# Gram triangle of 64 features: transposes two lots ahead of the products, and the last turn inside TensorE's loop

## The chip, the cores and the metric

One core of a Trainium2 chip. The metric is device time of one launch in microseconds (us), a median over runs. TensorE is called PE here, VectorE DVE, ScalarE ACT, GpSimd POOL, and the engine that issues the transfers SP.

## The reference

The input is a float32 tensor `x` of 2048 samples, 64 features and 128 dimensions. For each sample the products of all pairs of features are formed, and the part above the diagonal is kept, 2016 values a sample:

```
def _L0_rec_ref(dense_features):
    ...
    gram = jnp.einsum('bfd,bgd->bfg', dense_features, dense_features)
    return gram[:, _IU, _JU]
```

The input has 67.1 MB, the output 16.5 MB.

## The kernel before

**Tiling.** The 2048 samples are 16 sets of 128 (SETS). A set has two halves (HALVES, index `e`), and a half has four lots (QUADS, index `q`), so a set has 8 lots (LOTS), numbered 0 to 7. A lot is 16 samples of 64 features: 1024 rows of 128 values, 512 KB, loaded by one transfer (L133) into one of the eight places of `x_rows`.

**PE.** `flip` (L167) turns a lot by 8 transposes of 128x128 (L177) into two banks of `flip_ps`. That tile is a ring of four banks (RING), which are two lots. Before each bank it waits until ACT has copied out what lay there (L174), before each lot until the lot has landed (L169). `gram(s, e)` (L180) forms the products of one half from `x_flipped`: 128 matmuls with 63 columns into `wide_ps` (L187), then 128 with 31 columns into `narrow_ps` (L194). It waits at L182 until the four lots of its half are in `x_flipped`, at L183 and L190 until the products before were moved out.

**The order on PE** (L199 to L208). The four lots 0 to 3 of set 0 are turned; then 15 passes of a hardware loop (`Fori`, L201), each with the transposes of lots 4 to 7, the products of half 0, the transposes of lots 0 to 3 of the next set, the products of half 1. The last set's three parts stand behind the loop as code of their own: transposes of lots 4 to 7, products of half 0, products of half 1. The order is written by hand; nothing plans it.

**ACT.** `flip_out` (L212) copies the turned lots to `x_flipped`: the first two lots of a group of four by banks (128x512 each), the other two in one copy each (128x1024). `narrow_out` (L224) copies `narrow_ps` to `columns`. `body` (L233) has the order. At the end ACT packs 14 of the last corner's rows (L245).

**DVE.** `wide_out` (L250) copies `wide_ps` to `columns` (L257). `corner_and_rows` (L271) turns the corner (L278), which only came from the wide products, and then the rows of the narrow ones, and `squares` (L285) turns the rest of the wide ones, all into `triangles` or `corner`. `body` (L291) has for set s: `wide_out` of half 0, `corner_and_rows` of set s-1, `wide_out` of half 1, `squares` of set s-1. Set 15's own follow behind the loop (L302, L303). `corner_and_rows` waits for the store of two sets earlier (L277).

**POOL** packs the turned corner into `triangles` (L122).

**SP** has one queue. For each lot n in turn it waits until PE has turned it and then loads lot n + 8 to the same place (L149, L150). Behind lot 7 of set s it stores set s-2 (L151 to L153). The last three sets' stores follow (L154 to L161).

Of the kernel before, what the change touches and what calls it, by code (L numbers as in the profile page):

```python
# [5 lines left out]
def build_gram_triangle(nc, x, out):  # L6
# [4 lines left out]
    P = 128  # L11
# [4 lines left out]
    QUADS = P // HALF  # L16


    SETS = B // P
    HALVES = 2  # L20
    LOT = HALF // HALVES
    FLIPS = LOT * F // P
    LOTS = HALVES * QUADS
    BANK = 512
    PER_BANK = BANK // P
    BANKS = FLIPS // PER_BANK
    RING = 2 * BANKS
    HALF_BANKS = QUADS * BANKS
    SET_BANKS = HALVES * HALF_BANKS
# [9 lines left out]
    x_lots = x.rearrange("(s q e b) f d -> s e q (b f) d", q=QUADS, e=HALVES, b=LOT)\  # L39
# [4 lines left out]
    with ctx:  # L44
        def sb(name, shape):
            return ctx.enter_context(nc.sbuf_tensor(name, shape, fp32))

        def ps(name, shape):
            return ctx.enter_context(nc.psum_tensor(name, shape, fp32))

        def sem(name):
            return ctx.enter_context(nc.semaphore(name))

        x_rows = sb("x_rows", [P, LOTS, FLIPS, D])
# [4 lines left out]
        ident = sb("ident", [P, P])  # L59
        flip_ps = ps("flip_ps", [P, RING * BANK])  # L60
# [5 lines left out]
        x_loaded = [sem(f"x_loaded{i}") for i in range(LOTS)]  # L66
        flip_in_psum = sem("flip_in_psum")
# [5 lines left out]
        narrow_moved = sem("narrow_moved")  # L73
# [20 lines left out]
        def last(s):  # L94
            return isinstance(s, int) and s == SETS - 1

        CORNERS = NARROW
        SQUARES = HALF // 2

# [29 lines left out]
        @block.sync  # L129
        def _(sp):  # L130
            def load(n):
                s, e, q = n // LOTS, n // QUADS % HALVES, n % QUADS
                sp.dma_start(x_rows[:, n % LOTS], x_lots[s, e, q]).then_inc(x_loaded[n % LOTS], 16)  # L133

            def store(s, a, b):
                sp.dma_start(out_sets[s][:, a:b], triangles[s % 2][:, PAD + a:PAD + b]).then_inc(stored[s % 2], 16)

            def store_set(s):
                sp.wait_ge(squares_done, (s + 1) * SQUARES)
                sp.wait_ge(corner_packed, s + 1)  # L140
                store(s, 0, TRI)

            for n in range(LOTS):
                load(n)
            for n in range(SETS * LOTS):
                s, e, q = n // LOTS, n // QUADS % HALVES, n % QUADS
                if n + LOTS < SETS * LOTS:

                    sp.wait_ge(flip_in_psum, (n + 1) * BANKS)  # L149
                    load(n + LOTS)  # L150
                if e == 1 and q == 3 and s >= 2:  # L151

                    store_set(s - 2)  # L153
            store_set(SETS - 2)  # L154
            sp.wait_ge(squares_done, (SETS - 1) * SQUARES + SQUARES // 2)
            store(SETS - 1, 0, row_start[HALF // 2])
            sp.wait_ge(squares_done, SETS * SQUARES)
            store(SETS - 1, row_start[HALF // 2], row_start[HALF])
            sp.wait_ge(corner_packed, SETS)
            sp.wait_ge(long_packed, 1)  # L160
            store(SETS - 1, row_start[HALF], TRI)  # L161
            for i in range(2):
                sp.wait_ge(stored[i], 16 * (SETS // 2 + (LAST_PARTS - 1 if i else 0)))

        @block.tensor
        def _(pe):
            def flip(s, e):  # L167
                for q in range(QUADS):
                    pe.wait_ge(x_loaded[e * QUADS + q], (s + 1) * 16)  # L169
                    for i in range(BANKS):  # L170
                        n = (e * QUADS + q) * BANKS + i
                        if not (first(s) and n < RING):

                            pe.wait_ge(flip_in_sbuf, s * SET_BANKS + (n - RING + 1))  # L174
                        for j in range(i * PER_BANK, (i + 1) * PER_BANK):
                            at = (n % RING * PER_BANK + j % PER_BANK) * P
                            t = pe.transpose(flip_ps[:, at:at + P], x_rows[:, e * QUADS + q, j, :], ident[:, :])  # L177
                        t.then_inc(flip_in_psum, 1)

            def gram(s, e):  # L180
                at = x_flipped[:, e].rearrange("d q (b f) -> d q b f", f=F)
                pe.wait_ge(flip_in_sbuf, s * SET_BANKS + (e + 1) * HALF_BANKS)  # L182
                pe.wait_ge(wide_moved, s * HALVES + (e + 1))  # L183
                for p in range(LOT):
                    for q in range(QUADS):
                        rows = at[:, q, p, :]
                        m = pe.matmul(wide_ps[q * HALF:(q + 1) * HALF, p * F:p * F + WIDE],  # L187
                                      rows[:, HALF:], rows[:, :WIDE], start=True, stop=True)
                m.then_inc(wide_in_psum, 1)
                pe.wait_ge(narrow_moved, s * HALVES + (e + 1))  # L190
                for p in range(LOT):
                    for q in range(QUADS):
                        rows = at[:, q, p, :]
                        m = pe.matmul(narrow_ps[q * HALF:(q + 1) * HALF, p * HALF:p * HALF + NARROW],  # L194
                                      rows[:, :HALF], rows[:, :NARROW], start=True, stop=True)
                m.then_inc(narrow_in_psum, 1)


            pe.wait_ge(ident_ready, 1)  # L199
            flip(0, 0)  # L200
            with pe.Fori(0, SETS - 1) as s:  # L201
                flip(s, 1)
                gram(s, 0)
                flip(s + 1, 0)
                gram(s, 1)
            flip(SETS - 1, 1)
            gram(SETS - 1, 0)
            gram(SETS - 1, 1)  # L208

        @block.scalar  # L210
        def _(act):
            def flip_out(s, e):  # L212

                for q in range(QUADS):
                    for a, b in ((0, 1), (1, 2)) if q < 2 else ((0, 2),):
                        n = (e * QUADS + q) * BANKS + b
                        act.wait_ge(flip_in_psum, s * SET_BANKS + n)

                        flips = slice(a * PER_BANK, b * PER_BANK)
                        rows = x_flipped[:, e, q].rearrange("d (p j) -> d p j", j=FLIPS)  # L220
                        lot = flip_ps[:, :].rearrange("d (l j p) -> d l p j", j=FLIPS, p=P)[:, q % 2]
                        act.activation(rows[:, :, flips], lot[:, :, flips], ACT.Copy).then_inc(flip_in_sbuf, b - a)  # L222

            def narrow_out(s, parity, e):  # L224
                act.wait_ge(narrow_in_psum, s * HALVES + (e + 1))
                if e == 0 and not (isinstance(s, int) and s < 2):

                    act.wait_ge(squares_done, (s - 1) * SQUARES)
                to = columns[parity][:, :NARROW, e * LOT:(e + 1) * LOT]
                products = narrow_ps[:, :].rearrange("r (k c) -> r c k", c=HALF)[:, :NARROW, :]  # L230
                act.activation(to, products, ACT.Copy).then_inc(narrow_moved, 1)  # L231

            def body(s, parity):  # L233
                flip_out(s, 1)
                narrow_out(s, parity, 0)
                if not last(s):
                    flip_out(s + 1, 0)
                narrow_out(s, parity, 1)

            flip_out(0, 0)  # L240
            over_sets(act, body)
            act.wait_ge(corner_turned, SETS)
            act.wait_ge(stored[1], 16 * (SETS // 2 - 1))
            for c in range(HALF, LONG):
                m = act.activation(*packed(1, c), ACT.Copy)  # L245
            m.then_inc(long_packed, 1)

        @block.vector
        def _(dve):
# [20 lines left out]

            def corner_and_rows(s, parity):  # L271
                dve.wait_ge(wide_moved, (s + 1) * HALVES + 1)
                dve.wait_ge(narrow_moved, (s + 1) * HALVES + 1)
                if not (isinstance(s, int) and s < 2):

                    dve.wait_ge(corner_packed, s - 1)
                    dve.wait_ge(stored[parity], (s - parity) * (16 // 2))  # L277
                dve.transpose(corner[parity][:, :, :], columns[parity][:, NARROW + HALF:, :]).then_inc(corner_turned, 1)  # L278
                for n in range(0, NARROW - 1, 2):
                    turn(parity, n, n + 1, place(n, False), place(n + 1, False))  # L280
                n = NARROW - 1
                dve.transpose(triangles[parity][:, place(n, False):place(n, False) + HALF], columns[parity][:, n, :])\  # L282
                    .then_inc(rows_turned, 1)
# [35 lines left out]
```

## Time and profile before

| | us |
|---|---|
| median of 3 runs | 257.22 |
| lowest and highest | 256.44, 259.04 |
| the profiled execution | 256.88 |
| its span, first to last instruction | 255.1 |
| PE busy | 221.2 |
| PE weight loads busy | 212.2 |
| ACT busy | 150.2 |
| DVE busy | 121.5 |
| POOL busy | 67.4 |

The profiled execution took 1.8 us more than its span, and the median of the runs is 0.34 us above it. The mean granted clock of PE was 0.964 of full speed. The busy times say which engine is fullest; where the end is set is told by the chain of waits, and by the order of time at the start, in one pass of the loop and at the end.

### The profile page before, as it was taken

How to read it: one execution, taken by the hardware profiler on the slowest of the kernel's cores; microseconds unless marked ns; L12 is line 12 of the kernel's file. 1: busy time of each engine (PE TensorE's matmuls, PEld its weight loads, DVE VectorE, ACT ScalarE, POOL GpSimd, SP SyncE). 2: the span in 40 equal slices, each digit the busy share in tenths (PEclk: the TensorE clock that was granted, in tenths of full speed). 3: DMA queues.
4: the chain of work that ended last, by engine and by line, in shares of the span. 5: the costliest groups of instructions: out<-in, count | busy, mean ns of one | idle time of the engine just before them, and what ended most of it. 6: DMA issues, size and time to landing. Idle time of an engine off the chain costs nothing.

```text
span 255.1 us, 20607 instructions
## 1 busy us (share of the span) xinstructions
PE 221.2 (87%) x9216; PEld 212.2 (83%) x9216; DVE 121.5 (48%) x562; ACT 150.2 (59%) x239; POOL 67.4 (26%) x488
## 2 busy tenths in 40 slices
PE   3957569999999999999999999999999999999410
PEld 3857569899998999999999999999999999998410
DVE  0010012636465656546363636565655546464584
ACT  3833326667776666666666677766666666666020
POOL 1000000606051422415060606051332406060611
PEclk9997959999999999999999999999999999999985
DMA  7997808889999999999999999999999999964034
GB/s 261 419 409 261 298 8 275 278 297 353 397 362 404 361 411 353 416 330 418 345 414 374 358 399 380 397 370 409 344 411 349 415 324 417 363 268 168 4 163 166
DMA packets 21041, 83.85 MB, mean 329 GB/s; under 512 B 2336, under 2 KB 2464, under 8 KB 21024
## 3 DMA queue, kind: packets, MB, share of 16 engines
q1 hardware_dynamic: 21024, 83.63, 86.8%
q8 instruction: 9, 0.15, 0.2%
q14 instruction: 8, 0.07, 0.1%
HBM read 67.11 MB, written 16.52 MB: 328 GB/s over the span
## 4 chain that ended last, share of the span: by engine, by line
PE 83%; issue 8%; DMA 4%; DVE 2%; SPq 1%; DVEq 0%
PE flip_ps L177 45%; PE wide_ps L187 24%; PE narrow_ps L194 14%; DMA x_rows<-x_dram 4%; DVE triangles L269 2%; SPq L133 1%; DVE corner L278 0%; DVEq L44 0%; DVE triangles L282 0%
## 5 line engine op out<-in xcount | busy, mean ns | idle before, releaser
L222 ACT ACTIVATE x_flipped<-flip_ps 128x512 f32<-128x512 f32 (+1 forms) x192 | 129.0, 743 | 18.7 <-PE flip_ps L177 18.4
L177 PE MATMUL flip_ps<-ident,x_rows 128*128 128x128 f32 x1024 | 123.8, 281 | 9.6 <-DMA x_rows<-x_dram 4.7
L177 PEld LDWEIGHTS flip_ps<-ident,x_rows 128*128 128x128 f32 x1024 | 115.9, 144 | 12.6 <-issue 10.9
L122 POOL COPY triangles<-corner 128x10 f32<-128x10 f32 (+30 forms) x482 | 66.7, 196 | 181.6 <-DVE corner L278 181.6
L257 DVE COPY columns<-wide_ps 128x1008 f32<-128x1008 f32 x32 | 38.6, 1207 | 128.4 <-PE wide_ps L187 128.4
L187 PE MATMUL wide_ps<-x_flipped 128*32 128x63 f32 x4096 | 63.4, 219 | 4.7 <-issue 4.7
L187 PEld LDWEIGHTS wide_ps<-x_flipped 128*32 128x32 f32 x4096 | 58.0, 110 | 10.2 <-issue 10.2
L269 DVE STREAM_TRANSPOSE triangles<-columns 128x64 f32<-128x64 f32 x496 | 65.7, 205 | 0.0
L231 ACT ACTIVATE columns<-narrow_ps 128x496 f32<-128x496 f32 x32 | 18.7, 584 | 78.3 <-PE narrow_ps L194 78.3
L194 PE MATMUL narrow_ps<-x_flipped 128*32 128x31 f32 x4096 | 43.2, 198 | 10.0 <-issue 10.0
L194 PEld LDWEIGHTS narrow_ps<-x_flipped 128*32 128x32 f32 x4096 | 40.8, 110 | 10.5 <-issue 10.5
L278 DVE STREAM_TRANSPOSE corner<-columns 128x992 f32<-128x992 f32 x16 | 19.2, 1202 | 0.9 <-issue 0.9
L282 DVE STREAM_TRANSPOSE triangles<-columns 128x32 f32<-128x32 f32 x16 | 2.7, 171 | 0.0
L245 ACT ACTIVATE triangles<-corner 128x31 f32<-128x31 f32 (+13 forms) x14 | 1.7, 209 | 1.3 <-DVE corner L278 1.3
L222 ACT ACT_TABLE_LOAD x1 | 1.3, 1283 | 0.7 <-PEq L313 0.7
L299 DVE MEMSET triangles<- 128x32 f32 x1 | 0.1, 85 | 0.8 <-PEq L313 0.8
L112 POOL TENSOR_SCALAR_AFFINE_SELECT ident<-ident 128x128 f32<-128x128 f32 x1 | 0.3, 292 | 0.2 <-POOL ident L110 0.2
L110 POOL MEMSET ident<- 128x128 f32 x1 | 0.2, 204 | 0.3 <-POOLq L313 0.3
L313 POOL MEMSET const-float32-0.0<- 128x1 f32 x1 | 0.1, 98 | 0.2 <-issue 0.2
L313 POOL MEMSET const-bfloat16-1.0<- 128x1 bf16 x1 | 0.1, 102 | 0.0
L313 POOL MEMSET const-uint8-127<- 128x1 uint8 x1 | 0.1, 102 | 0.0
L313 POOL MEMSET const-float32-1.0<- 128x1 f32 x1 | 0.1, 98 | 0.0
(1 smaller groups left out, 0.1 us busy)
## 6 DMA issues: line engine op xcount, KB each, us to landing
x_rows<-x_dram SPq DMA_DIRECT2D x128, 512.0 KB, 7.8
out_dram<-triangles SPq DMA_DIRECT2D x15, 1008.0 KB, 10.6
out_dram<-triangles SPq DMA_DIRECT2D x1, 444.0 KB, 2.5
out_dram<-triangles SPq DMA_DIRECT2D x1, 316.0 KB, 2.3
out_dram<-triangles SPq DMA_DIRECT2D x1, 248.0 KB, 2.5
```

Source lines behind the costliest of these rows:

```text
L122: m = pool.tensor_copy(*packed(parity, c))
L133: sp.dma_start(x_rows[:, n % LOTS], x_lots[s, e, q]).then_inc(x_loaded[n % LOTS], 16)
L177: t = pe.transpose(flip_ps[:, at:at + P], x_rows[:, e * QUADS + q, j, :], ident[:, :])
L187: m = pe.matmul(wide_ps[q * HALF:(q + 1) * HALF, p * F:p * F + WIDE], rows[:, HALF:], rows[:, :WIDE], start=True, stop=True)
L194: m = pe.matmul(narrow_ps[q * HALF:(q + 1) * HALF, p * HALF:p * HALF + NARROW], rows[:, :HALF], rows[:, :NARROW], start=True, stop=True)
L222: act.activation(rows[:, :, flips], lot[:, :, flips], ACT.Copy).then_inc(flip_in_sbuf, b - a)
L231: act.activation(to, products, ACT.Copy).then_inc(narrow_moved, 1)
L245: m = act.activation(*packed(1, c), ACT.Copy)
L257: dve.tensor_copy(to, products).then_inc(wide_moved, 1)
L269: return dve.transpose(to, rows)
L278: dve.transpose(corner[parity][:, :, :], columns[parity][:, NARROW + HALF:, :]).then_inc(corner_turned, 1)
L282: dve.transpose(triangles[parity][:, place(n, False):place(n, False) + HALF], columns[parity][:, n, :])\
```

## The change

PE turns three lots ahead of the loop in place of four. A pass of the loop has the transposes of lots 3 to 5, the products of half 0, the transposes of lots 6 and 7 and of lots 0 and 1 of the next set, the products of half 1, and the transposes of lot 2 of the next set. The loop has 16 passes, and nothing follows it. So the last pass turns lots 0, 1 and 2 of a set 16 that doesn't exist. For these SP loads 64 KB each (the first of the eight slices, from the last set's data) so that PE's wait for a landed lot is met; nothing reads what they give. ACT copies lots 0 and 1 of it out, not lot 2. ACT's order follows PE's: the first two lots behind products by banks, the other two whole. On DVE the wait for the narrow products moves from ahead of the corner's transpose to behind it.

```diff
+        BEYOND = 3
...
                     sp.wait_ge(flip_in_psum, (n + 1) * BANKS)
                     load(n + LOTS)
+                elif n % LOTS < BEYOND:
+
+                    sp.wait_ge(flip_in_psum, (n + 1) * BANKS)
+                    sp.dma_start(x_rows[:, n % LOTS, 0, :], x_lots[s, e, q][:, 0, :]).then_inc(x_loaded[n % LOTS], 16)
...
-            def flip(s, e):
-                for q in range(QUADS):
-                    pe.wait_ge(x_loaded[e * QUADS + q], (s + 1) * 16)
+            def flip(s, lots):
+                for l in lots:
+                    pe.wait_ge(x_loaded[l], (s + 1) * 16)
...
             pe.wait_ge(ident_ready, 1)
-            flip(0, 0)
-            with pe.Fori(0, SETS - 1) as s:
-                flip(s, 1)
+            flip(0, range(0, 3))
+            with pe.Fori(0, SETS) as s:
+                flip(s, range(3, 6))
                 gram(s, 0)
-                flip(s + 1, 0)
+                flip(s, range(6, 8))
+                flip(s + 1, range(0, 2))
                 gram(s, 1)
-            flip(SETS - 1, 1)
-            gram(SETS - 1, 0)
-            gram(SETS - 1, 1)
+                flip(s + 1, range(2, 3))
...
-            def flip_out(s, e):
-
-                for q in range(QUADS):
-                    for a, b in ((0, 1), (1, 2)) if q < 2 else ((0, 2),):
-                        n = (e * QUADS + q) * BANKS + b
-                        act.wait_ge(flip_in_psum, s * SET_BANKS + n)
+            def flip_out(s, lots, one_by_one):
+                for l in lots:
+                    e, q = l // QUADS, l % QUADS
+
+                    for a, b in ((0, 1), (1, 2)) if one_by_one else ((0, 2),):
+                        act.wait_ge(flip_in_psum, s * SET_BANKS + (l * BANKS + b))
...
             def body(s, parity):
-                flip_out(s, 1)
+                flip_out(s, range(2, 4), True)
+                flip_out(s, range(4, 6), False)
                 narrow_out(s, parity, 0)
-                if not last(s):
-                    flip_out(s + 1, 0)
+                flip_out(s, range(6, 8), True)
+                flip_out(s + 1, range(0, 2), False)
                 narrow_out(s, parity, 1)
 
-            flip_out(0, 0)
+            flip_out(0, range(0, 2), True)
...
                 dve.wait_ge(wide_moved, (s + 1) * HALVES + 1)
-                dve.wait_ge(narrow_moved, (s + 1) * HALVES + 1)
...
                 dve.transpose(corner[parity][:, :, :], columns[parity][:, NARROW + HALF:, :]).then_inc(corner_turned, 1)
+                dve.wait_ge(narrow_moved, (s + 1) * HALVES + 1)
```

## Rows read from the trace of the kernel before

**Rows 1.** The page, the chain that ended last, by engine and by line

```profile
PE 83%; issue 8%; DMA 4%; DVE 2%; SPq 1%; DVEq 0%
```

**Rows 2.** The chain in order of time (start us, us, what), two turns mid-run

```profile
91.94 0.31 issue
92.25 3.71 PE flip_ps L177 x32
95.96 1.90 PE wide_ps L187 x128
97.86 1.12 PE narrow_ps L194 x79
98.97 3.64 PE flip_ps L177 x32
102.62 1.90 PE wide_ps L187 x128
```

**Rows 3.** Waits of PE, 40 to 230 us (total, times, longest), and the chain where the loop is left

```profile
PE flip_ps L177 <- issue: 4.3, 13, 0.5
...
228.94 0.09 issue
229.02 3.69 PE flip_ps L177 x32
```

**Rows 4.** Timeline of the end (start, us, line, operation, count, [idle before])

```profile
229.02 3.69 PE L177 MATMUL flip_ps<-ident,x_rows 128*128 128x128 f32 x32
237.35 0.63 PE L194 MATMUL narrow_ps<-x_flipped 128*32 128x31 f32 x48 [2.02 <-issue]
237.84 1.30 PE L187 MATMUL wide_ps<-x_flipped 128*32 128x63 f32 x79
241.18 0.88 PE L187 MATMUL wide_ps<-x_flipped 128*32 128x63 f32 x49 [2.04 <-issue]
241.87 0.89 PE L194 MATMUL narrow_ps<-x_flipped 128*32 128x31 f32 x79
242.12 1.21 DVE L257 COPY columns<-wide_ps 128x1008 f32<-128x1008 f32 x1 [3.13 <-PE wide_ps L187]
243.24 2.13 DVE L269 STREAM_TRANSPOSE triangles<-columns 128x64 f32<-128x64 f32 x16
244.91 0.63 PE L194 MATMUL narrow_ps<-x_flipped 128*32 128x31 f32 x49 [2.16 <-issue]
245.59 0.58 ACT L231 ACTIVATE columns<-narrow_ps 128x496 f32<-128x496 f32 x1 [6.98 <-PE narrow_ps L194]
246.26 1.21 DVE L278 STREAM_TRANSPOSE corner<-columns 128x992 f32<-128x992 f32 x1 [0.88 <-issue]
```

**Rows 5.** The page, DMA queues: packets, MB, share of 16 engines

```profile
q8 instruction: 9, 0.15, 0.2%
```

**Rows 6.** The chain in order of time, the first pass

```profile
14.64 1.90 PE wide_ps L187 x128
16.73 4.00 issue
21.83 5.23 PE flip_ps L177 x32
28.83 2.66 issue
33.36 1.86 issue
35.88 5.07 PE flip_ps L177 x32
```

**Rows 7.** Timeline of the start, lots 4 and 5, then lot 7

```profile
10.12 2.01 PE L177 MATMUL flip_ps<-ident,x_rows 128*128 128x128 f32 x16 [0.30 <-ACT x_flipped L222]
13.55 1.09 PE L177 MATMUL flip_ps<-ident,x_rows 128*128 128x128 f32 x8 [0.19 <-DMA x_rows<-x_dram]
```

**Rows 8.** Stretches: us, PE PEld DVE ACT POOL busy, clock, DMA share, GB/s

```profile
15.00:20.00 5.00, 1.73 (x136) 1.63 (x126) 1.21 (x1) 0.77 (x1) 0.00 (x0) 1.00 1.03 408
35.00:40.00 5.00, 4.55 (x38) 4.42 (x38) 0.00 (x0) 2.88 (x5) 0.00 (x0) 0.63 0.22 63
201.85:215.55 13.70, 13.39 (x577) 12.90 (x577) 7.58 (x36) 9.18 (x15) 4.29 (x31) 1.00 0.98 374
```

**Rows 9.** Loads issued from 65.9 and from 203.0 us: starts, then issue to landing

```profile
L133 SPq DMA_DIRECT2D x_rows<-x_dram x8: 327/328/328, 65.9 to 75.2; - x8
DMA to landing us min/median/max: 5.3/7.3/8.3
...
L133 SPq DMA_DIRECT2D x_rows<-x_dram x8: 327/328/328, 203.0 to 212.2; - x8
DMA to landing us min/median/max: 7.1/8.9/10.3
```

**Rows 10.** The same of the last four loads

```profile
L133 SPq DMA_DIRECT2D x_rows<-x_dram x4: 328/328/328, 216.7 to 219.3; - x4
DMA to landing us min/median/max: 7.2/8.0/8.6
```

**Rows 11.** Stores issued from 206.0 to 219.7 us, issue to landing

```profile
DMA to landing us min/median/max: 11.5/11.5/11.6
```

More of the change, by code:

```diff
@@ L166, in _ @@
         def _(pe):
-            def flip(s, e):
-                for q in range(QUADS):
-                    pe.wait_ge(x_loaded[e * QUADS + q], (s + 1) * 16)
+            def flip(s, lots):
+                for l in lots:
+                    pe.wait_ge(x_loaded[l], (s + 1) * 16)
                     for i in range(BANKS):
-                        n = (e * QUADS + q) * BANKS + i
+                        n = l * BANKS + i
                         if not (first(s) and n < RING):
@@ L176, in flip @@
                             at = (n % RING * PER_BANK + j % PER_BANK) * P
-                            t = pe.transpose(flip_ps[:, at:at + P], x_rows[:, e * QUADS + q, j, :], ident[:, :])
+                            t = pe.transpose(flip_ps[:, at:at + P], x_rows[:, l, j, :], ident[:, :])
                         t.then_inc(flip_in_psum, 1)
```

## The prediction, made before the change was run

> **What bounds the kernel now.** I began with the page's chain of waits: 83% of the span is PE and 8% is "issue", time in which PE waited for nothing the profile shows [rows 1]. The reader should see that PE sets the pace and that no data is late, so the question is what "issue" is and where it lies. The chain in order of time answers that, in three places.
>
> In the middle, one pass takes twice (transposes 3.64, wide 1.90, narrow 1.12), or 13.32 us, plus 0.31 of "issue" and 0.07 of a slower start where the loop goes back: 13.70 in all [rows 2]. There are 13 such gaps, 4.3 us in total [rows 3].
>
> In the last set three more gaps of 2.02, 2.04 and 2.16 us stand among the matmuls [rows 4]. Between one gap and the next lie 48 + 80 and then 49 + 79 matmuls, 128 each time, and each goes with a weight load, so 256 instructions. The page has 9 packets on PE's instruction queue for 0.15 MB, about 16.7 KB each [rows 5]. I read the gaps as PE running out of code: a block of 256 instructions is asked for when PE enters the block ahead of it. From the end of one gap to the end of the next it took 241.18 - 237.35 = 3.83 and 244.91 - 241.18 = 3.73 us, while 128 matmuls run in about 1.8. The Trainium skill ("Runtime: NRT & Kernel Launch", Instruction fetch mechanics) says the same of the unit, 16 KiB blocks of 256 instructions fetched while the current one runs, but calls the cost mostly hidden; these rows show about 2 us of each not hidden among matmuls.
>
> In the first pass the same happens: 4.00, 2.66 and 1.86 us [rows 6]. Nine packets for 16 sets mean that later passes fetch nothing.
>
> **The code behind the loop (removed).** It holds the last set's transposes and all three late gaps. Without it no new block is reached at the end. The gaps ahead of the last wide matmul are 2.02 + 2.04 = 4.06 us; the third lies in the narrow ones and shows only in what follows them.
>
> **Two lots fewer ahead of the first products.** Before, the wide products begin at 14.64; lot 5's transposes end at 10.12 + 2.01 = 12.13 [rows 6, 7]. Half 0 needs only lots 0 to 3, and the ring wait in lot 5's second bank is for lot 3's second bank, so the wait at L182 adds nothing. The lead is up to 2.5 us. It has to survive the first pass's code gaps. There the block that ends the first gap came 20.72 - 15.0 = 5.7 us after PE entered the one ahead of it (near the 25th wide matmul), with the transfers at a share of 1.03 [rows 8]. After the change PE enters that block at about 12.8, and has the next at 18.5 instead of 20.7: lead 2.2. The four lots that follow still run at the lower clock, 5.2 us as now (granted 0.63 in a like stretch, a mix of the 1.2 and 2.4 GHz levels) [rows 6, 8]. The next block's edge moves by 32 instructions from the middle of them towards the wide products, so less slow work covers its fetch: I put the second gap at 3.8 instead of 2.66, and the third at 1.4 for 1.86, as it now falls early in lot 2 with the transfers idle. After these 18.5 + 1.2 + 5.2 + 1.9 + 3.8 + 1.8 = 32.4 PE is at the next group of four lots, which has the third gap and 5.1 us of transposes: 38.9, for 40.95 before. The lead I take is 2.0 us; bounds 0 (the gaps eat it) and 2.5.
>
> **The loop goes back within transposes.** The gap now follows narrow matmuls, 128 of them in little over a microsecond, where PE has little queued. Lot 2's eight transposes last 8 x 0.114 = 0.91 us [rows 2], over twice the 0.38 of a back step, and their waits are met long ahead. If the sequencer runs ahead of PE, all is hidden: 13 x 0.38 = 4.9 us. The rows don't show whether it does. Bounds: 4.9 saved; nothing saved, and two gaps more on the path (first and fifteenth pass), +0.7. I take 4.9, as 0.91 is the nearest measured cover. The Trainium skill ("TensorE: Matmul & The Clock Gate") gives PE a queue of 64, deeper than the 16 entries of lot 2; by that the gap goes altogether, and no run here shows the depth.
>
> **Three lots that nobody reads.** Lots 0 and 1 of set 16 stand ahead of the last products: in the order of the last set, four lots (3.64) now lie between its two products, where none did. Lot 2 comes behind the last product and off the path. ACT's two copies run while PE forms products, where it has nothing to do. SP's three small loads are issued behind lots 0, 1 and 2 of set 15, ahead of the store of set 13, which has to wait for its squares anyway. The first goes behind the store of set 12, which landed 11.5 us after its issue at 219.7 [rows 11]; moved by what the transfers can gain (2.0 + 0.4, below) it lands at about 228.8, the small load just behind, and lot 0 is wanted at about 230.6. Cost 0, with 1.5 as the bound.
>
> **SP's order.** The store of set s-2 stands behind lot 7, now between the two products: 4.8 us later against them. Issued some 5.3 us after the half's products begin (3.02 + 1.82 + 0.5) and landing in 11.5 us [rows 11], it is there at 16.8, when DVE could begin the corner of set s at 13.3 + 1.90 + 1.25 = 16.5. Corner and rows, 1.2 + 2.1, still end 1.8 us before the next wide products (21.9), and POOL behind it packs for 4.3 of 13.7 us [rows 8], so nothing reaches PE: 0.
>
> **DVE's moved wait.** Inside the loop the narrow products were moved long ago: 0. At the end the corner began at 246.26, which is 4.20 after the last wide matmul (242.06), held by the late narrow ones. Copy and squares end at 245.37, 3.31 after it [rows 4]. With narrow matmuls unbroken, ACT has moved them by 242.06 + 1.12 + 0.7, earlier than that, so the corner begins 3.35 after the wide ones under either order of waits: 0.85 saved, and the reordering itself gives nothing.
>
> **The sum.** The last set's first four lots began at 229.02 [rows 4]; now 229.02 - 2.0 - 4.9 = 222.1. Then 3.69 + 3.02 + 3.64 + 1.90 = 12.25 to the last wide matmul: 234.4 (before 242.06). Corner at +3.35, and from there the 255.1 - 246.26 = 8.84 of before: 246.5 us span, 8.6 less. With the 1.8 around the span the execution is 248.3, and by the ratio of median to it (257.22 / 256.88) 248.7.
>
> **The rivals.**
> *The back step stays visible (B).* A branch that waits until PE's queue is empty costs its 0.38 wherever it stands. For it: the gap is nearly the same each pass. Against: on leaving the loop, with the same transposes next, only 0.09 was seen [rows 3], so it is the branch and not the change of work, and a branch is what can be run ahead of. Time 248.7 + 4.9 + 0.7 = 254.3; half hidden, 251.5.
>
> *The transfers become the bound (C).* Their share is already 0.98 to 1.03 in a full pass [rows 8], and the median landing was 7.3 us at 66 us and 8.9 at 203 [rows 9]. If they need 13.7 us a pass whatever PE does, they can only start earlier, by 2.0 + 0.4. The last four landed from 216.7 + 7.2 to 219.3 + 8.6 [rows 10], so now from 221.5 to 225.5. PE wants lots 4 and 5 at 223.9 and 224.8, lots 6 and 7 at 228.8 and later. So about 2 us of room is left, and if a pass of transfers is 2 to 3% slower under the new order (0.27 to 0.4 us, 13 times), PE waits 1.5 to 3.2: 250.2 to 251.9.
>
> *The loop's blocks are fetched again (D), slower than before.* The Trainium skill, same section as above, says that a taken branch whose target is outside a window of two blocks forces a fetch; the loop has about five blocks. The 14 back steps before cost 0.3 each and 9 packets in all [rows 3, 5], so the trace speaks against it for this loop. The new loop's end lies within a few instructions of a block's edge, which is where it could differ. Each back step would cost one fetch of 3.7 us: 15 x 3.7 = 56, about 309 us. It decides from (257.2 - 248.7) / 15 = 0.57 us a back step, against the 0.38 seen now.
>
> *It doesn't do what it says (E).* Lead lost in the first pass and the back step visible: 256.3, no change.
>
> **How the numbers follow.** My forecast 0.50, B with its half 0.22, C 0.18, D 0.04, E 0.06. Under 1% (2.6 us) a measurement of this kernel can't be told from no change, so faster takes the forecast, C and B nearly whole: 0.88; same 0.07; slower 0.05. The range goes from 247.0 (0.5 more lead, and the second gap 1.2 shorter, as it was) to B's 254.3.
>
> **What would show it.** Instruction packets on PE's queue: 5 or 6 in place of 9, and no "issue" gap behind 40 us. A full pass: 13.3 us; at 13.7 with an issue gap of 0.3 within the transposes it is B, with a wait for `x_rows` it is C, above 14 it is D. First wide products at about 12.1, the group of four lots ending near 38.9. The last wide matmul at 234.4, the corner 3.35 later. A wrong start of the fetch clock, or loads that land more than 1.5 us later than I have them, would spoil the sum.

## The result, and the profile after

| | before | after |
|---|---|---|
| median, us | 257.9 (4 runs) | 246.81 (4 runs) |
| lowest and highest | 256.44, 259.04 | 244.37, 249.01 |
| the profiled execution | 256.88 | 248.46 |
| its span | 255.1 | 246.6 |

The ratio is 0.951, 95% interval 0.943 to 0.958: faster. It leaves out executions more than 1.5% above the shortest of the same kernel, here 248.46 and 249.01, so it lies below the ratio of the medians, 0.957. I had forecast 248.7 with a range from 247.0: the direction was right, the measured time lies 0.2 us below the range. The profiled execution came out as summed, though (span 246.5 forecast, 246.6 measured); the gap is between that execution and the median. With five more rounds (experiment 1) the changed kernel has 247.49, which is inside the range, and a ratio of 0.961. Eleven executions of it are on record in all, one of 245.76 beside the table's four and the six of experiment 1; their median is 246.80, so the miss is small but stands.

The page of the changed kernel: PE's busy time and matmuls, the instruction queue of PE, and the shares of the chain.

```profile
PE 223.8 (91%) x9240; PEld 216.1 (88%) x9240; DVE 121.4 (49%) x562; ACT 152.4 (62%) x243; POOL 67.4 (27%) x488
...
q8 instruction: 5, 0.08, 0.1%
...
PE 90%; issue 4%; DVE 3%; DMA 1%; DVEq 0%
```

Five packets on PE's instruction queue stand where nine stood [rows 5], "issue" fell from 8% of the chain to 4% [rows 1], and PE has 24 transposes more (9240 - 9216).

Its chain in order of time, the first pass (start us, us, what), for [rows 6]:

```profile
11.79 1.90 PE wide_ps L192 x128
...
14.09 3.92 issue
...
19.22 4.93 PE flip_ps L182 x32
...
26.09 4.29 issue
...
32.30 1.05 PE flip_ps L182 x4
33.35 0.45 issue
33.80 5.74 PE flip_ps L182 x28
39.54 1.90 PE wide_ps L192 x128
```

The first products start 2.85 us sooner, at 11.79. Both large gaps are still there, and the group of four lots at 32.30 ends at 39.54, where the same group ended at 40.95 before: of the lead, 1.4 us is left. I call that the end of the third group; everything behind it is the part of the kernel that I can compare from one execution to the next.

The same chain mid-run, for [rows 2], and PE's waits on issue over the whole span, for [rows 3]:

```profile
102.50 3.64 PE flip_ps L182 x32
106.14 1.90 PE wide_ps L192 x128
...
115.82 3.64 PE flip_ps L182 x32
```

```profile
PE narrow_ps L199 <- issue: 8.2, 2, 4.3
PE flip_ps L182 <- DMA x_rows<-x_dram: 4.3, 1, 4.3
PE flip_ps L182 <- issue: 0.4, 1, 0.4
```

A pass is 115.82 - 102.50 = 13.32 us, with no gap in it; 13 gaps with 4.3 us were there. The three lines are all of PE's waits: two code gaps, the third of 0.4, and the first load.

The end, from the timeline (idle before in brackets), for [rows 4]:

```profile
232.62 1.97 PE L192 MATMUL wide_ps<-x_flipped 128*32 128x63 f32 x128
234.40 1.30 PE L199 MATMUL narrow_ps<-x_flipped 128*32 128x31 f32 x128
234.65 1.21 DVE L265 COPY columns<-wide_ps 128x1008 f32<-128x1008 f32 x1 [2.34 <-PE wide_ps L192]
...
237.83 1.17 DVE L285 STREAM_TRANSPOSE corner<-columns 128x992 f32<-128x992 f32 x1
```

The products are unbroken; the last wide matmul ends at 234.63 (234.4 forecast), and the corner begins 3.20 later without a wait ahead of it.

### The profile page after: what moved, and what is told of

Same layout as the page of the kernel before. It is cut to its first block, busy times and chain, and to the rows that moved or that the text cites. A ratio compares the mean times of both kernels' runs of the same rounds, so it can differ in the third digit from the quotient of the medians.

```text
span 246.6 us, 20673 instructions
## 1 busy us (share of the span) xinstructions
PE 223.8 (91%) x9240; PEld 216.1 (88%) x9240; DVE 121.4 (49%) x562; ACT 152.4 (62%) x243; POOL 67.4 (27%) x488
## 4 chain that ended last, share of the span: by engine, by line
PE 90%; issue 4%; DVE 3%; DMA 1%; DVEq 0%
PE flip_ps L182 51%; PE wide_ps L192 25%; PE narrow_ps L199 15%; DVE triangles L277 2%; DMA x_rows<-x_dram 1%; DVE columns L265 0%; DVE corner L285 0%; DVEq L44 0%; DVE triangles L290 0%
## 5 line engine op out<-in xcount | busy, mean ns | idle before, releaser
L229 ACT ACTIVATE x_flipped<-flip_ps 128x512 f32<-128x512 f32 (+1 forms) x196 | 131.3, 740 | 14.1 <-PE flip_ps L182 14.0
L182 PE MATMUL flip_ps<-ident,x_rows 128*128 128x128 f32 x1048 | 128.1, 283 | 4.8 <-DMA x_rows<-x_dram 4.3
L182 PEld LDWEIGHTS flip_ps<-ident,x_rows 128*128 128x128 f32 x1048 | 119.7, 145 | 6.6 <-issue 5.1
```

Of the source, the lines that this page charges most:

```text
L182: t = pe.transpose(flip_ps[:, at:at + P], x_rows[:, l, j, :], ident[:, :])
```

## The experiments

Twelve runs were made. The theory (A) has three parts. (1) PE asks for each block of 256 instructions when it enters the one ahead; in straight code of short matmuls it then stands still. (2) A back step, the loop's jump to its own start, costs 0.38 us and can be hidden behind transposes queued in front of it. (3) Executions differ in the first pass only. Ratios are to the kernel before, whose median was 257.26 us beside experiments 1 to 4, 257.81 beside 5 to 8 and 256.98 beside 9 to 12; times of different groups are therefore compared by ratio.

### 1. The changed kernel again

> The changed kernel again, for more executions of it: its spans so far lie from 242.6 to 246.6 us. Theory A: the executions differ only in the first pass, in how long PE runs at the lower clock level behind its two code gaps (4.8 us over the two groups of transposes in the profile seen); from the second pass on every pass is 13.32 us. A profile with a span under 244 would then have its third group of four lots end 2 to 4 us earlier than 39.5 and the same 13.32 behind it. Theory B: they differ in the passes themselves (transfers); then a pass of the shorter one is under 13.3. Time 244 to 249, ratio to the kernel before 0.945 to 0.965.

247.49 us (245.38 to 249.64), ratio 0.961 (0.957 to 0.966). The profiled execution had a span of 247.8. Its chain up to the end of the third group:

```profile
3.06 8.80 DMA x_rows<-x_dram
...
13.07 1.90 PE wide_ps L192 x128
...
27.15 3.76 issue
...
34.87 5.83 PE flip_ps L182 x28
40.71 1.90 PE wide_ps L192 x128
```

From there to the end of the span it is 247.8 - 40.71 = 207.1 us, as in the first profile (246.6 - 39.54 = 207.1). So the 1.2 us between the two executions lie wholly ahead of 40.71, and they are not the code gaps or the clock, as theory A has it: the first products began at 13.07 in place of 11.79, 1.28 later, because a load landed late (at 11.86). From there to the end of the third group it is 27.6 us here and 27.75 in the first profile. Over the 11 executions recorded so far the span goes from 242.6 to 247.8. The profile fell on a long one both times, so the short ones are read from experiments 3 and 12, whose PE code in the first pass is the same.

### 2. Only the back step as before

```diff
-            flip(0, range(0, 3))
+            flip(0, range(0, 2))
             with pe.Fori(0, SETS) as s:
-                flip(s, range(3, 6))
+                flip(s, range(2, 6))
...
                 gram(s, 1)
-                flip(s + 1, range(2, 3))
```

BEYOND, the number of small loads, goes from 3 to 2 with it.

> The changed kernel with only the place of the back step undone: two lots ahead of the loop, and the pass ends behind the products of half 1, so that one more lot of set 16 falls away behind the last product. Theory A (the gap of the back step was hidden because it now stands within transposes): gaps of 0.31 us come back, a pass is 13.70, 15 passes cost 5.3 to 5.7 us: 5.5 us over the changed kernel, about 250 to 252. Rival (a pass is 13.32 for another reason, such as the lots' order): a pass stays 13.32 and the time is that of the changed kernel.

251.09 us, ratio 0.978 (0.974 to 0.982): 3.6 us over the changed kernel, less than the 5.5 expected. The gaps are back, 15 of them; two from the chain:

```profile
98.73 0.31 issue
99.04 3.71 PE flip_ps L182 x32
...
112.42 0.31 issue
```

A pass is 13.69. So nothing but the place of the step makes the 0.37. What the expectation left out: the loop's code now ends ahead of a block's edge (four packets in the page, not five), so the third gap is gone, and the third group of this execution ended at 34.26 us, 5.3 ahead of the changed kernel's in its first profile. The start gives back a part of what the steps cost.

### 3. The last set as code behind the loop

```diff
-            with pe.Fori(0, SETS) as s:
+            with pe.Fori(0, SETS - 1) as s:
...
+            flip(SETS - 1, range(3, 6))
+            gram(SETS - 1, 0)
+            flip(SETS - 1, range(6, 8))
+            gram(SETS - 1, 1)
```

The three small loads, and ACT's copies of set 16, go with it.

> The changed kernel with its last set behind the loop as code of its own, so with no lots of set 16 ahead of the last product. Theory A (PE asks for a block of 256 instructions when it enters the one ahead of it, 3.7 us): one gap of about 2.1 us in the products of half 0, one of about 0.4 ahead of the last wide matmul, one of about 2 in the last narrow ones that holds the corner by 0.8; two lots (1.82) less: in sum 1 to 1.5 us longer than the changed kernel. Rival (code costs nothing among so many transposes): 1.8 us shorter. Instruction packets on PE's queue 9 or 10.

248.33 us, ratio 0.962 (0.956 to 0.967), which the time alone cannot tell from the changed kernel's. The profile can. Its chain at the end, and its third group:

```profile
226.23 2.17 issue
...
229.51 2.04 ACT x_flipped L233 x4
...
231.59 2.01 PE wide_ps L192 x128
...
234.30 2.43 issue
```

```profile
33.56 3.44 PE flip_ps L182 x28
37.00 1.90 PE wide_ps L192 x128
```

Gaps of 2.17 and 2.43 us stand where 2.1 and about 2 were worked out, and the page has 9 packets. Between them, in place of the small code gap, PE waits for ACT, whose copy of the narrow products the first gap had made late. From the third group to the end it is 245.8 - 37.00 = 208.8 us, against 207.1: 1.7 more, with two lots fewer. The third group itself ended at 37.00, which with 207.1 behind it would be a span of 244.1 for the changed kernel.

### 4. Only the last set into the loop

The kernel before with `Fori(0, SETS)`, nothing behind it, and four small loads for set 16.

> The kernel before with only its last set taken into the loop: 16 passes with the transposes four lots ahead as before, and four lots of set 16 ahead of the last product. Theory A: the late code gaps (4.06 us ahead of the last wide matmul, 0.85 behind it) go, four lots (3.64) and one more back step (0.3) come: 1.0 us shorter than the kernel before, a pass stays 13.70. Rival (that the last set's code was the larger part of the gain): 4 us or more shorter.

256.38 us, ratio 0.997 (0.995 to 0.999): 0.8 us shorter, 1.0 forecast. So taking the code away is worth next to nothing alone, because four lots that nobody reads stand ahead of the last product. The page has 5 packets, and PE's waits have 15 back steps with 4.8 us.

### 5. Loads held while the first block is fetched

```diff
+                    if n == 0:
+                        sp.wait_ge(wide_moved, 2)
                     load(n + LOTS)
```

> The changed kernel, with the load of lot 8 and all behind it held until DVE has moved the first wide products (about 15.0 us), so that the transfers are idle when PE asks for the block whose lack is its first gap. Theory A (a block takes 3.4 to 3.8 us with idle transfers and 5 to 6 among bulk loads): the first gap shrinks from 3.7 to 3.9 to about 2.3 us. The time then falls by 1.5 us, more if PE's clock stays up. Rival (the block's time does not hang on the loads): the first gap stays 3.7 to 3.9 and the time is that of the changed kernel or longer, as lots 8 and 9 come later.

244.62 us, ratio 0.952 (0.948 to 0.957). Two stretches of this kernel, then one of the changed kernel (us, busy of the engines, clock, DMA share, GB/s):

```profile
12.00:15.60 3.60, 2.15 (x172) 2.04 (x161) 1.21 (x1) 0.94 (x1) 0.00 (x0) 1.00 0.13 48
31.67:35.11 3.44, 3.44 (x32) 3.10 (x36) 0.00 (x0) 2.45 (x4) 0.00 (x0) 1.00 0.42 151
```

```profile
12.00:18.00 6.00, 2.09 (x166) 1.98 (x154) 1.21 (x1) 0.91 (x1) 0.00 (x0) 1.00 1.02 407
```

```profile
15.57 0.94 PE L201 MATMUL narrow_ps<-x_flipped 128*32 128x31 f32 x86 [1.46 <-issue]
```

With the transfers at 0.13 in place of 1.02 the first gap is 1.46 us (timeline line of this kernel), not 3.92. PE then waits 1.44 for lot 9, which came late. The second stretch is the third group's transposes at a clock of 1.00, in 3.44 us for the changed kernel's 5.74. By the ratios the time is 2.2 us under experiment 1's (0.952 for 0.961), an interval that barely touches, and no lower than in the first measurement (0.951). So what the time gains is not settled; the shorter gap is. The other holds agree: the first gap is 1.44, 1.18 and 1.73 us in experiments 7, 9 and 10, and 3.65 to 3.92 in the seven profiles of kernels that turn two lots ahead and hold no load (the changed kernel, experiments 1, 2, 3, 6, 11 and 12).

### 6. The back step four transposes earlier

```diff
-            flip(0, range(0, 3))
+            flip(0, range(0, 2))
+            flip(0, range(2, 3), range(0, 1))
             with pe.Fori(0, SETS) as s:
+                flip(s, range(2, 3), range(1, 2))
                 flip(s, range(3, 6))
...
-                flip(s + 1, range(2, 3))
+                flip(s + 1, range(2, 3), range(0, 1))
```

The third argument is the banks of the lot that are turned.

> The changed kernel with the back step four transposes earlier, in the middle of lot 2: the loop's last instructions then lie ahead of the block edge that made the third gap. Theory A (blocks of 256, and a queue that hides the step behind four transposes of 0.46 us, over 0.38): four packets instead of five, no third gap of 0.4 us in the first pass, a pass stays 13.32; 0.5 to 1 us less than the changed kernel. If the queue needs the cover of eight, a pass is 13.4 to 13.7 and the time 1 to 5 us more. Rival (the edge isn't where I put it): five packets, no change.

247.21 us, ratio 0.954 (0.950 to 0.958), no difference from the changed kernel that its two measurements allow. Theory A fell for the edge: five packets, and the third gap is there (2.0 us), where the step now stands; experiment 11 says more. For the step it held: the chain has groups of 3.64 at 95.03, 101.69 and 108.35, a pass of 13.32. Four transposes (0.46 us) hide it whole.

### 7. Both, and the load of lot 14 held as well

Beside experiment 6's edit:

```diff
+                    if n == 0:
+                        sp.wait_ge(wide_moved, 2)
+                    if n == 6:
+                        sp.wait_ge(wide_moved, 3)
                     load(n + LOTS)
```

> Both edits together, and the load of lot 14 and all behind it also held until DVE has moved the second wide products (about 27 us): so both code gaps of the first pass have idle transfers. Theory A: gaps of about 2.3 and 2 us in place of 3.9 and 4.3, the third gone; 4 us less than the changed kernel, near 243.5. Rival (the held loads are missed later): PE waits for x_rows in the second or third pass, and the time is no less.

245.03 us, ratio 0.946 (0.942 to 0.951), the lowest ratio of all. By the ratios that is 3.8 us under experiment 1 (0.961) and 1.1 under the first measurement (0.951), where 4 were expected (experiment 5 has the lowest median, and their intervals overlap). The two large gaps of 8.2 us are down to this, from its waits of PE:

```profile
PE flip_ps L187 <- DMA x_rows<-x_dram: 6.4, 3, 4.3
PE flip_ps L187 <- issue: 2.5, 1, 2.5
PE narrow_ps L204 <- issue: 2.0, 2, 1.4
```

2.0 us in the narrow products; but 2.1 us of waits for held loads came (6.4 for 4.3), and the third gap grew to 2.5.

### 8. The kernel before again

> The kernel before, for a second profile of it. Theory A (its executions differ in the first pass alone, as those of the changed kernel): the distance from the end of its third group of four lots (40.95 in the profile before) to the end of the span is 214.15 us again, within 0.4 us, and what differs lies ahead of it.

One execution, 256.39 us. The third group ended at 41.02, and to the end of the span it is 254.6 - 41.02 = 213.6 us, for 214.15: 0.57 apart, more than the 0.4 allowed. The difference lies at the end, in a code gap and in the wait ahead of the corner, for [rows 4]:

```profile
239.20 1.77 issue
...
245.16 0.61 issue
```

2.04 and 0.88 there: 0.54 between them. So the kernel before varied in its late fetches too; the changed one has none.

### 9 and 10. Holds that end sooner

```diff
+                    if n == 0:
+                        sp.wait_ge(wide_in_psum, 1)
+                    if n == 6:
+                        sp.wait_ge(wide_moved, 3)
                     load(n + LOTS)
```

Experiment 10 has only the first of the two.

> The changed kernel with the load of lot 8 held only until PE has formed the first wide products (13.7 us, not DVE's copy at 15.0), and the load of lot 14 until DVE has moved the second ones. Theory A: the first block still arrives among idle transfers, near 15.8, gap under 2 us; lots 8 and 9 land 1.3 us sooner than with the first hold, so PE waits for them 1 us instead of 2; second gap about 2 us instead of 3.5 to 4.3. Time 3 to 4 us under the changed kernel (247.5), 243.5 to 244.5. Rival: the loads now run into the fetch again, first gap 3 or more, and the gain goes.

> The same with the first hold alone. Theory A: first gap under 2 us, second gap 3.5 to 4.3 as in the changed kernel; 1 to 1.5 us longer than with both holds, 244.5 to 245.5. Rival (the second gap doesn't hang on the loads of lots 14 and later): the same time as with both.

247.04 (ratio 0.955, 0.950 to 0.960) and 247.19 us (0.960, 0.956 to 0.964): both times missed, no gain over the changed kernel. The chain of experiment 10:

```profile
14.56 1.73 issue
...
20.88 0.23 PE wide_ps L194 x5
21.11 1.36 issue
...
24.42 4.26 issue
...
32.37 6.00 PE flip_ps L184 x28
```

The first gap shrank as expected (1.73), yet PE now reaches the next edge, five wide matmuls in, before that block is there, and waits 1.36 at a place where no gap was. That fits part (1) of the theory: where each block is asked for only when the one ahead is entered, a gap saved early is met again at the next edge. Experiment 9 shows it twice. Its second hold left 2.06 us in the narrow products for the 4.26 here, and the third gap grew to 3.14; in sum PE waited 8.0 us for code in it (1.18, 1.63, 2.06, 3.14), and 7.4 in experiment 10. The last 28 transposes of experiment 10's third group then took 6.00 us.

### 11. The back step behind one transpose

As experiment 6, with the lot split behind its first transpose:

```diff
-            flip(0, range(0, 3))
+            flip(0, range(0, 2))
+            flip(0, range(2, 3), range(0, 1))
             with pe.Fori(0, SETS) as s:
+                flip(s, range(2, 3), range(1, FLIPS))
                 flip(s, range(3, 6))
...
-                flip(s + 1, range(2, 3))
+                flip(s + 1, range(2, 3), range(0, 1))
```

> The changed kernel with the back step behind the first transpose of lot 2, so that 0.114 us of queued transposes cover it; the order of the work is the same. Theory A (the step, 0.38 us, is hidden by as much work as lies queued in front of it): a pass is 13.32 + 0.38 - 0.11 = 13.6 us, 4 us longer in all. Rival (any transpose in front is enough, because the sequencer is ahead as soon as one slow instruction stands there, or because the narrow ones' queue counts too): a pass is 13.32 to 13.4.

248.28 us in one execution. Its chain:

```profile
106.53 3.64 PE flip_ps L185 x32
...
113.19 0.26 PE flip_ps L185
113.45 0.04 issue
113.49 3.57 PE flip_ps L185 x31
```

The group with the step takes 0.26 + 0.04 + 3.57 = 3.88 us by its starts and ends, for 3.64: 0.24 of 0.38 stays visible, 0.27 expected. A pass is 13.55. Behind no transpose it is 0.38, behind one 0.24, behind four 0.

This kernel also has what experiment 6 was after: four packets, and no third gap. Its first pass waits 7.3 us for code in two places, and its third group ends at 35.70, for 38.60 in experiment 6. The edge that makes the third gap, behind the fourth transpose of lot 2 in the changed kernel, is not reached when the loop ends behind the first. A step that is both wholly hidden and ahead of the edge was not run.

### 12. DVE's wait as before

```diff
+                dve.wait_ge(narrow_moved, (s + 1) * HALVES + 1)
...
                 dve.transpose(corner[parity][:, :, :], columns[parity][:, NARROW + HALF:, :]).then_inc(corner_turned, 1)
-                dve.wait_ge(narrow_moved, (s + 1) * HALVES + 1)
```

> The changed kernel with the wait for the narrow products ahead of the corner's transpose again, as it was. Theory A (without the late code gaps the narrow products are moved before DVE is through with the squares): the corner still begins 3.2 to 3.35 us after the last wide matmul, and the time is that of the changed kernel. Rival (the moved wait is part of the gain): the corner begins later, the time is 0.5 to 0.9 us longer.

246.28 us, ratio 0.955 (0.950 to 0.960). The corner began at 236.50, 3.21 after the last wide matmul ended at 233.29: the moved wait gives nothing.

```profile
27.54 1.63 issue
...
33.09 5.11 PE flip_ps L182 x28
38.20 1.90 PE wide_ps L192 x128
```

Its third group ended at 38.20, and 245.3 - 38.20 = 207.1 us are behind it, the same once more.

## Why the prediction was right or wrong

**What bounded the kernel: right.** Code gaps and the back step were the "issue" time. Experiments 2, 6 and 11 change where the step stands, and the pass goes 13.69, 13.32, 13.55.

**The code behind the loop: right.** Nine packets to five, the late gaps gone. Experiment 3 puts them back at 2.17 and 2.43 us. The Trainium skill ("Runtime: NRT & Kernel Launch", Instruction fetch mechanics) has the unit as measured; that the cost is mostly hidden does not hold among these matmuls, where 3.92 and 4.29 us of two fetches were visible.

**The lots that nobody reads: right.** PE's time between the last set's two products is 3.64 us as forecast, and no load, copy or store around them was late: in the first profile PE waits for no data at all after the first load.

**The back step: right.** 13.70 to 13.32, all hidden; B falls. The 13 steps of before were worth more than the 4.9 summed: 4.3 of gaps and 13 x 0.07 of slower starts are 5.2. The Trainium skill ("TensorE: Matmul & The Clock Gate", Architectural detail: the array is 16× 32×32, not 1× 128×128) gives PE a queue of 64. What 16 entries of lot 2 hid agrees with it, but eight entries did it too (experiment 6), so no run here shows the depth.

**The transfers: C falls.** A pass moved its bytes in 13.32 us, stretch of the changed kernel:

```profile
186.07:199.39 13.32, 13.32 (x580) 12.90 (x584) 7.57 (x35) 9.09 (x15) 4.30 (x31) 1.00 1.00 398
```

PE has no wait for `x_rows` behind the first load. The same bytes go in a shorter pass: over eleven passes each the rate is 381 GB/s before (64.80 to 215.55) and 392 after (66.18 to 212.70), at shares of 1.00 and 1.01. **D falls:** five packets for 16 passes, and no gap at a back step. **E falls.**

**The end: right, 0.15 off.** The corner 3.20 behind the wide matmul for 3.35, and DVE's reordering worth nothing (experiment 12).

**The first pass: here it failed.** The terms of the prediction against what the profiles have:

| | forecast | first profile | exp. 1 | exp. 12 | exp. 3 |
|---|---|---|---|---|---|
| first products begin | 12.1 | 11.79 | 13.07 | 12.12 | 12.36 |
| second and third gap, in sum | 5.2 | 4.7 | 4.8 | 3.7 | 4.0 |
| transposes of the second and third group, in sum | 10.3 | 11.7 | 12.0 | 11.6 | 9.2 |
| third group ends | 38.9 | 39.54 | 40.71 | 38.20 | 37.00 |
| lead (before: 40.95) | 2.0, bounds 0 to 2.5 | 1.4 | 0.2 | 2.75 | 3.95 |
| granted clock, first products to there | | 0.75 | 0.75 | 0.80 | 0.86 |
| from there to the end of the span | 207.6 | 207.1 | 207.1 | 207.1 | |
| span | 246.5 | 246.6 | 247.8 | 245.3 | 244.1 worked out |

All four have one and the same PE code up to the third group. In the first profile the lead is 0.6 less than forecast and what follows is 0.5 less as well (0.3 by the back steps, 0.15 by the corner), so that the sum came out to 0.1 us is luck: two errors cancel.

The steps that failed are two. The first is the size of the first pass. The sum has the second group "at the lower clock, 5.2 us as now" and "5.1 us of transposes" for the third, 10.3 together, and "bounds 0 (the gaps eat it) and 2.5" for the lead. I took the clock's cost as one fixed figure from one execution. It is not: the two groups took 9.2 to 12.0 us, and the lead went from 0.2 to 3.95. The third group's last 28 transposes alone took 5.74, 5.83, 5.11 and 3.44 us (in the order of the table). The granted clock over them, first in the changed kernel and then in experiment 3:

```profile
33.80:39.54 5.74, 5.74 (x32) 5.57 (x36) 0.00 (x0) 3.00 (x5) 0.00 (x0) 0.56 0.55 171
```

```profile
33.56:37.00 3.44, 3.44 (x32) 3.09 (x36) 0.00 (x0) 2.46 (x4) 0.00 (x0) 1.00 0.46 158
```

0.56, mostly the 1.2 GHz level, against 1.00, the 2.4 GHz one: 2.3 us for the same work. The gaps vary less than they seem to: the second was 4.29, 3.76, 1.63 and 3.03 us (3.8 forecast), but a short one was followed by a long third one, and their sum stays between 3.7 and 4.8. The start of the first products, which hangs on a load's landing, adds up to 1.3.

The second step is "by the ratio of median to it (257.22 / 256.88)", from the profiled execution to the median. It added 0.34; measured, the median lies 1.65 below the profiled execution. The changed kernel's executions spread over 5 us of span (242.6 to 247.8), and the profile fell on the long side. The low end of the range took 1.7 off the sum for the first pass (0.5 of lead, 1.2 of the second gap) and nothing for this step, and so stood 0.2 us too high. With the lead of 3.95 that experiment 3 shows as the bound, it would have been 248.7 - 1.95 = 246.75.

**Still open.** The short executions of the changed kernel, 242.6 to 243.9, have no profile, so that they are short by the clock is likely and not shown. For it: their mean granted clock is 0.985, 0.974 and 0.971, and 0.959 and 0.960 in the two of 246.6 and 246.3. In experiment 1 the order is less clear (0.974 at 246.1, 0.973 at 243.5). What decides when the clock is given back was not settled either. The length of the second gap alone does not: the last 28 transposes took 5.11 us behind one of 1.63, 3.44 behind 3.03 and behind 3.48 (experiment 5), 5.83 behind 3.76. That bulk loads lengthen a fetch is shown for the first gap; for the second it is not: it was short with a load held (2.06 in experiment 9) and with none held (1.63 in experiment 12, 1.94 in experiment 6). And three of the eleven executions took 2.6 to 3.0 us more than their span, where those of the kernel before took about 1.8 in every one; where that time goes no profile here shows.

## What to carry to other kernels

Put a loop's back step behind a handful of slow instructions with their waits long met: here it cost nothing behind four transposes or more, and 0.38 us every pass behind short matmuls. Straight code of short matmuls cost about 2 us a block of 256 instructions beyond its own time at the end of this kernel, so count what a peeled last turn fetches, and count against it what the same turn in the loop does for nothing: with four lots ahead the two nearly cancelled (0.8 us). Where a kernel's start has gaps in which the clock can fall, one profiled execution is a sample: take the spread of the runs into the range.

## What the runs showed that I had not expected

- A fetch of PE's code hangs on the bulk loads. The first gap was 3.92 us with the transfers at a share of 1.02, and 1.46 with 0.13. Holding loads gave the lowest medians here (244.62 and 245.03, experiments 5 and 7, ratios 0.952 and 0.946). Of these only experiment 7's lies clear of the changed kernel's second measurement, 0.961, and neither of its first, 0.951.
- A share of 1.00 of the transfer engines was no ceiling: 381 GB/s went with 1.00 and 392 with 1.01.
- The stores landed sooner, by the pages 7.8 us after issue in the median for 10.6. It goes with the new order and not with the shorter pass: in experiment 2, whose pass is 13.69 and whose stores are issued as in the changed kernel, it is 7.9, and in experiment 4, with the order of before, 11.5. They are now issued in the middle of a group of loads rather than behind one; why that helps was not tested.
